# Routing weights spread by DMA instead of TensorE, and the expert layers of a MetaFormer block issued eight experts at a time

**Profile.** One profiled execution on the slowest core, in us unless ns is written; L12 is line 12 of the kernel. 1 busy time (PEld: TensorE's weight loads), 2 busy tenths in 40 slices (PEclk: granted clock), 3 DMA queues, 4 the chain that ended last, 5 costly groups with the idle time before them and its releaser, 6 DMA issues.

```text
span 134.6 us, 2740 instructions
## 1 busy us (share of the span) xinstructions
PE 126.6 (94%) x954; PEld 102.9 (76%) x954; DVE 85.4 (63%) x252; ACT 95.2 (71%) x220; POOL 22.3 (17%) x22
## 2 busy tenths in 40 slices
PE   7999699999999999979999899999999999999970
PEld 7498699999998899957875786776867668677640
DVE  0528899999976986974693099946318072270793
ACT  3357999999984928359994797493984939759400
POOL 4005999300000000230720004000000000000000
PEclk9999999999999999999999999999999999999999
DMA  4779300000000000000000000010000100001001
GB/s 123 227 167 215 100 2 0 0 5 0 0 2 0 5 0 0 5 0 0 0 0 0 5 2 0 2 39 5 0 0 0 39 5 0 0 0 39 0 7 39
DMA packets 3655, 3.48 MB, mean 26 GB/s; under 512 B 978, under 2 KB 3258, under 8 KB 3642
## 3 DMA queue, kind: packets, MB, share of 16 engines
q1 hardware_dynamic: 3264, 3.09, 9.0%
q10 hardware_dynamic: 378, 0.22, 0.6%
HBM read 2.78 MB, written 0.52 MB: 25 GB/s over the span
## 4 chain that ended last, share of the span: by engine, by line
PE 90%; DVE 4%; ACT 2%; issue 2%; POOL 0%; DVEq 0%; ACTq 0%; POOLq 0%
PE PS L911 61%; PE PS L1131 20%; PE PS L1012 3%; PE PS L1049 2%; ACT MS L390 1%; PE PS L1018 1%; DVE SQ L834 1%; PE PS L1035 1%; DVE XP L840 1%; PE PS L1086 1%; PE PS L1089 1%; ACT KR L428 1%; DVE BAND L605 1%; ACT XS L490 0%; DVE MS L657 0%
## 5 line engine op out<-in xcount | busy, mean ns | idle before, releaser
L516 ACT ACTIVATE MS<-PS,B 128x512 f32<-128x512 f32 x48 | 30.1, 694 | 12.3 <-PE PS L911 12.2
L834 DVE SCALAR_TENSOR_TENSOR SQ<-PS,B,BAND 128x256 f32<-128x256 f32 x32 | 14.1, 479 | 28.6 <-ACT XP L499 10.1
L911 PE MATMUL PS<-QP,BAND 128*128 128x120 f32 (+2 forms) x240 | 27.0, 275 | 0.8 <-DVE QP L667 0.8
L911 PEld LDWEIGHTS PS<-QP,BAND 128*128 128x128 f32 x240 | 26.9, 192 | 1.0 <-issue 1.0
L911 PE MATMUL PS<-XS,W1H 128*128 128x512 f32 x64 | 26.7, 416 | 0.7 <-ACT XS L490 0.7
L911 PE MATMUL PS<-XS,W1L 128*128 128x512 f32 x64 | 25.3, 395 | 0.0
L1131 PE MATMUL PS<-MS,W 128*64 128x256 f32 x192 | 22.3, 383 | 0.0
L1131 PEld LDWEIGHTS PS<-MS,W 128*64 128x64 f32 x192 | 13.2, 137 | 7.4 <-issue 0.4
L413 ACT ACTIVATE BAND<-RS,PW 128x80 f32<-128x80 f32 x64 | 17.2, 434 | 0.0
L911 PEld LDWEIGHTS PS<-XS,W1H 128*128 128x128 f32 x64 | 12.1, 189 | 5.3 <-issue 2.1
L840 DVE TENSOR_TENSOR XP<-XP,SQ 128x256 f32<-128x256 f32 x32 | 13.4, 420 | 0.6
(11 more groups left out here) (120 smaller groups left out, 172.6 us busy)
## 6 DMA issues: line engine op xcount, KB each, us to landing
W<-in_w_dram SPq DMA_DIRECT2D x3, 512.0 KB, 6.8
X<-in_x_dram SPq DMA_DIRECT2D x2, 256.0 KB, 3.2
out_dram<-XP SPq DMA_DIRECT2D x4, 128.0 KB, 1.7
VEC<-in_vectors_dram SPq DMA_DIRECT2D x1, 132.0 KB, 3.1
SELF<-in_select_dram ACTq DMA_DIRECT2D x1, 100.8 KB
WQ<-in_w_qkv_dram SPq DMA_DIRECT2D x2, 48.0 KB, 3.4
PW<-in_w_pw_dram SPq DMA_DIRECT2D x1, 96.0 KB, 3.1
CST<-in_consts_dram SPq DMA_DIRECT2D x1, 85.0 KB, 3.3
```

The lines of the kernel that those rows point to most:

```text
L516: act.activation(hidden(n), PS[:, h_bank(n), :], ACT.Gelu, bias=B1[:, k:k + 1]).then_inc(gelu_done, 1)
L834: dve.scalar_tensor_tensor(out=WY[:, e % 2, :], in0=PS[:, y_bank(s, e), N * (e % 2):N * (e % 2) + N], scalar=B2[:, e:e + 1], in1=WB[:, s % ...
L911: return pe.matmul(PS[0:parts, bank, cols[0]:cols[1]], lhsT, rhs, start=start, stop=stop)
```

**Old kernel.**

| what | value |
| --- | --- |
| time, median of 3 runs | 136.04 us (135.68 to 136.23) |
| profiled execution: its own time | 136.38 us |
| profiled execution: span | 134.6 us |
| TensorE matmuls busy (PE) | 126.6 us, 94% of the span |
| ScalarE busy (ACT) | 95.2 us, 71% |
| VectorE busy (DVE) | 85.4 us, 63% |
| GpSimd busy (POOL) | 22.3 us, 17% |
| chain that ended last, share of PE | 90% |
| granted TensorE clock over the span | 1.00 |
| a 256 KB load of x, issue to landing | 3.2 us (median) |
| a 128 KB store of the output, issue to landing | 1.7 us (median) |

**Computes.**

```python
# x: (8, 64, 16, 16) float32
x = x + conv_attention(layernorm_channels(x))     # qkv, depthwise 5x5, grouped 1x1, relu linear attention, proj, BN
t = to_tokens(x)                                  # (8, 256, 64)
xf = layernorm_tokens(t).reshape(-1, 64)
top_w, top_i = top_k(xf @ Wg + bg, 2)
top_w = softmax(top_w)
w_dense = sum(one_hot(top_i, 8) * top_w[..., None], axis=1)      # (2048, 8)
out = 0
for e in range(8):
    h = gelu(xf @ W1[e] + b1[e])                  # 64 -> 256
    out = out + w_dense[:, e:e + 1] * (h @ W2[e] + b2[e])        # 256 -> 64
x = from_tokens(t + out)
```

**Modification.** The one-hot matmuls and their evictions are gone. The routing weights of a pair (16 rows by 256 tokens) are transposed in float32 (`tokens`), copied to the tile WT, written by DMA to a scratch tensor in DRAM, and read back into WB by four DMAs of 256 KB that repeat each row over 64 partitions. The hidden buffers grow from 16 to 32 of 512 columns, placed in MS, QP, VM, KR and two in BAND. TensorE now issues the first layers of all eight experts of a pair, then the second layers of the last four experts of the pair before and of the first four of this pair. Results of the second layer go to three PSUM banks in turn, and in the last pair each expert has a bank of its own; there GpSimd adds experts 0 to 6 and VectorE only expert 7. `tokens(0)` stands ahead of `xt(3)`. In the convolution GpSimd builds bands 0 and 1 (before: band 1), VectorE no longer builds band 0, and the scaling of qkv is shared 8 to 8 between VectorE and ScalarE (before 6 to 10). Left out of the diff: constants, semaphores, and the functions that counted the uses of the shared banks.

```diff
-        HRING, IN_MS = 16, 12
-        hidden_more = late(HRING - IN_MS, PT)
+        homes = [t[:, PT * k:PT * k + PT] for t in (
+            MS[:, :, :].rearrange("p j c -> p (j c)"), QP[:, :, :].rearrange("p g n -> p (g n)"),
+            VM[:, :, :, :, :, :].rearrange("p s h r b v -> p (s h r b v)"), KR[:, :, :, :].rearrange("p s r k -> p (s r k)"),
+            late(2 * PT)) for k in range(t.shape[1] // PT)]
+        HRING = len(homes)
+        assert HRING == 2 * KC * E
...
-            slot = n % HRING
-            return MS[:, :, :].rearrange("p j c -> p (j c)")[:, PT * slot:PT * slot + PT] if slot < IN_MS \
-                else hidden_more[:, slot - IN_MS, :]
+            return homes[n % HRING]
...
-        SCALED_V, SCALED_S = 6, 10
-        ON_POOL = 1
+        SCALED_V, SCALED_S = 8, 8
+        ON_POOL = 2
...
-        Y_BANKS, LAST_Y_BANK = (2, 3), 6
-        MISC = (5, 4)
+        Y_BANKS, LAST_Y_BANKS = (2, 3, 4), (2, 3, 4, 5, 0, 1, 6, 7)
+        TOKEN_BANK = 5
         GATE_BANKS = 1, 4
...
-        def y_bank(s, e):
-
-            return LAST_Y_BANK if s == PAIRS - 1 and e == E - 1 else Y_BANKS[e // 2 % 2]
+        def y_part(s, e):
+
+            bank, at = (LAST_Y_BANKS[e], 0) if s == PAIRS - 1 else (Y_BANKS[(E * s + e) // 2 % 3], N * (e % 2))
+            return bank, at, at + N
...
+        spread = nc.dram_tensor("spread_dram", (PAIRS, 2 * E, N), F32, kind="Internal").ap()
...
-            for s in range(PAIRS):
+
+            def spread_weights(s):
+                sp.wait_ge(wt_read, s + 1)
+                sp.dma_start(spread[s], WT[:, s % 2, :]).then_inc(wt_out, 16)
+                sp.wait_ge(wt_out, 16 * (s + 1))
+                if s >= 2:
+                    sp.wait_ge(y_read, E * (s - 1))
+                for quad in range(2):
+                    for b in range(2):
+                        rows = slice(E * b + QUAD * quad, E * b + QUAD * quad + QUAD)
+                        sp.dma_start(WB[C * b:C * b + C, s % 2, QUAD * quad:QUAD * quad + QUAD, :],
+                                     spread[s, rows, :].unsqueeze(0).broadcast_to([C, QUAD, N]))\
+                            .then_inc(wb_in[s % 2][quad], 16)
+
+            def store(s):
                 sp.wait_ge(out_ready, s + 1)
                 sp.dma_start(out[2 * s:2 * s + 2].rearrange("b c y x -> (b c) (y x)"), outs[:, s, :]).then_inc(stored, 16)
+
+            spread_weights(0)
+            spread_weights(1)
+            store(0)
+            spread_weights(2)
+            store(1)
+            spread_weights(3)
+            store(2)
+            store(3)
...
-            pool.tensor_tensor(*band_factors(ON_POOL), ALU.mult).then_inc(band_p, 1)
+            for g in range(ON_POOL):
+                pool.tensor_tensor(*band_factors(g), ALU.mult).then_inc(band_p, 1)
...
+
+            s = PAIRS - 1
+            pool.wait_ge(tokens_read, PAIRS)
+            for e in range(E - 1):
+                pool.wait_ge(y_read, E * s + e + 1)
+                if e >= 1:
+                    pool.wait_ge(added, e)
+                pool.tensor_tensor(outs[:, s, :], outs[:, s, :], WY[:, e % 2, :], ALU.add).then_inc(added, 1)
...
-            for j in range(6):
+            for j in range(SCALED_S):
                 scale_qkv(j, 1)
-            for j in range(6, 8):
-                for h in range(2):
-                    scale_qkv(j, h)
...
-                act.wait_ge(cst_in, 16)
-                act.activation(PICK[:, :, :, :].rearrange("p e b c -> p (e b) c"),
-                               CST[:, C_ROWS:C_ROWS + 2 * E].unsqueeze(2).broadcast_to([128, 2 * E, C]),
-                               ACT.Copy).then_inc(pick_set, 1)
...
             def read_tokens(s):
-                n = misc_use(s, 0)
-                act.wait_ge(misc_ready, uses_before(n) + 1)
+                act.wait_ge(turned, s + 1)
                 if s >= 2:
-                    act.wait_ge(misc_ready, uses_before(misc_use(s - 1, 0)))
-                act.activation(WT[0:4 * E, s % 2, :], PS[0:4 * E, MISC[n % 2], N:2 * N], ACT.Copy).then_inc(wt_read, 1)
-                act.activation(outs[:, s, :], PS[:, MISC[n % 2], 0:N], ACT.Copy).then_inc(misc_read[n % 2], 1)
-
-            def read_weights(s, ep):
-
-                n = misc_use(s, 1 + ep)
-                act.wait_ge(misc_ready, uses_before(n) + 1)
-                if s >= 2:
-                    act.wait_ge(y_read, E * (s - 2) + 2 * ep + 2)
-                act.activation(WB[:, s % 2, 2 * ep:2 * ep + 2, :].rearrange("p e n -> p (e n)"),
-                               PS[:, MISC[n % 2], :], ACT.Copy).then_inc(misc_read[n % 2], 1)
+                    act.wait_ge(wt_out, 16 * (s - 1))
+                act.activation(WT[:, s % 2, :], PS[0:2 * E, TOKEN_BANK, N:2 * N], ACT.Copy).then_inc(wt_read, 1)
+                act.activation(outs[:, s, :], PS[:, TOKEN_BANK, 0:N], ACT.Copy).then_inc(tokens_read, 1)
...
             high(3)
+            read_tokens(0)
             copy_xs(3)
-            read_tokens(0)
             gelu(0, 7)
-            read_weights(0, 0)
-            gelu(1, 0)
-            read_weights(0, 1)
-            gelu(1, 1)
-            gelu(1, 2)
...
-                gelu(PAIRS - 1, QUAD + k)
-                read_weights(PAIRS - 1, k)
+            for s in range(1, PAIRS):
+                for e in range(E):
+                    gelu(s, e)
+                    if e == (5 if s == 1 else 1):
+                        read_tokens(s)
...
             for j in range(SCALED_V):
                 scale_qkv(j)
-            dve.wait_ge(rs_copied, 3)
-            dve.wait_ge(rs_copied_v, 1)
-            dve.wait_ge(pw_in, 16)
-            bands(0)
             dve.wait_ge(scaled_v, SCALED_V)
             dve.wait_ge(scaled_s, SCALED_S)
-            dve.wait_ge(pads_set, 6)
+            dve.wait_ge(pads_set, 5)
...
+                if h == 1:
+                    dve.wait_ge(rs_copied, 3)
+                    dve.wait_ge(rs_copied_v, 1)
+                    dve.wait_ge(pw_in, 16)
                 if h > 0:
                     bands(3 * h)
                     bands(3 * h + 1)
...
                 for b in range(2):
-                    i = dve.tensor_tensor(WDN[:, pairs, :, b, :], O1.rearrange("p (s b h) e -> p b s h e", b=2, h=2)[:, b],
-                                          O2.rearrange("p (s b h) e -> p b s h e", b=2, h=2)[:, b], ALU.add)
-                link(i)
-                whole = WDN[:, pairs].rearrange("p s h b e -> p (s h) (b e)")
-                parts = WDS[:, pairs].rearrange("p s h k b e -> p k (s h) (b e)")
-                link(dve.tensor_copy(parts[:, 0].bitcast(F32R), whole))
-                dve.tensor_tensor(parts[:, 1].bitcast(F32R), whole, parts[:, 0], ALU.subtract).then_inc(wds_ready, 1)
+                    dve.tensor_tensor(WDN[:, pairs, :, b, :], O1.rearrange("p (s b h) e -> p b s h e", b=2, h=2)[:, b],
+                                      O2.rearrange("p (s b h) e -> p b s h e", b=2, h=2)[:, b], ALU.add)\
+                        .then_inc(wdn_ready, 1)
             def combine(s, ep):
-                for n in (misc_use(s, 0), misc_use(s, 1 + ep)):
-                    dve.wait_ge(misc_read[n % 2], reads_before(n) + 1)
+                dve.wait_ge(tokens_read, s + 1)
+                dve.wait_ge(wb_in[s % 2][2 * ep // QUAD], 32 * (s // 2 + 1))
                 if s >= 1 and ep == 0:
                     dve.wait_ge(out_ready, s)
                 def weigh(e):
-                    dve.scalar_tensor_tensor(out=WY[:, e % 2, :], in0=PS[:, y_bank(s, e), N * (e % 2):N * (e % 2) + N],
+                    bank, at, end = y_part(s, e)
+                    dve.scalar_tensor_tensor(out=WY[:, e % 2, :], in0=PS[:, bank, at:end],
                                              scalar=B2[:, e:e + 1], in1=WB[:, s % 2, e, :], op0=ALU.add, op1=ALU.mult)\
                         .then_inc(y_read, 1)
...
-                if y_bank(s, 2 * ep) == y_bank(s, 2 * ep + 1):
+                if s < PAIRS - 1:
                     dve.wait_ge(w2_done, E * s + 2 * ep + 2)
                     weigh(2 * ep)
                     weigh(2 * ep + 1)
@@ -852,8 +822,12 @@
                 else:
                     for e in range(2 * ep, 2 * ep + 2):
                         dve.wait_ge(w2_done, E * s + e + 1)
+                        if e >= 2:
+                            dve.wait_ge(added, e - 1)
                         weigh(e)
-                        add_up(e)
+                    if ep == E // 2 - 1:
+                        dve.wait_ge(added, E - 1)
+                        add_up(E - 1)
...
-            combine(0, 0)
             read_gates(1)
-            combine(0, 1)
             gaps(1)
             places(1)
-            combine(0, 2)
             softmax(1)
-            for n in range(3, PAIRS * E // 2):
+            for n in range(PAIRS * E // 2):
                 combine(*divmod(n, E // 2))
...
-                    if 3 * h + q == ON_POOL:
-                        pe.wait_ge(band_p, 1)
```

(148 more changed lines are left out.)

1 line of the change is left out of this document (removed).

**Predicted.** TensorE was taken to bound nearly all of the kernel, 90% of the chain that ended last. Terms: -3.7 - 0.6 - 0.6 - 0.9 + 3.0 - 0.5 = -3.3 us, so 132.7 us, range 131.2 to 135.0.

**After the run.** Change in run time: -3.1%.

The changed kernel took 131.84 and 131.90 us, against 136.04 us before: ratio 0.9694, 95% interval 0.9656 to 0.9731, which is 4.2 us. The forecast was 132.7 us. Two more of its executions are left out of this ratio, one of 136.02 us at a granted TensorE clock of 0.969 and one of 313.54 us at 1.00, whose cause is not known because no trace of it exists.

A forecast was written before the change was run, and what follows sets the result against it.

The forecast's parts named there:

- one-hot matmuls gone, 32 x 0.117: TensorE's queue: two one-hot matmuls hold it 0.23 us, so removing all 32 saves 3.7 us.
- band 0 off VectorE, scaling shared evenly: At the start: VectorE's band 0, 0.73 us on the chain, goes to GpSimd, saving about 0.6 us.
- token transposes of the first pair: At 73.69 us: `tokens(0)` ahead of `xt(3)` removes most of TensorE's 0.73 us standstill, saving about 0.6 us.
- GpSimd's adds at the end: After the last matmul: GpSimd adds in about 0.7 us each, cutting the 2.0 us tail to about 1.1; saves 0.9 us.
- TensorE waits for GELUs: First-layer bursts of pairs 1 to 3: GELU takes 0.61 us per half expert, TensorE 0.47 us; costs 3.0 us.
- fewer changes between the layers: On TensorE: fewer switches between first and second layers save 0.5 us.
- The DMAs: Routing weights have some 10 us before VectorE needs them, against an estimated 7 us out and back; likeliest cost nothing.
- weights that come late in every pair: Strongest slower case: weights late by about 2.5 us for four pairs, VectorE then blocking the second layers; 143 us.

**Why the prediction was right in sum, and which terms were wrong.**

The main cause of the 4.2 us is that 32 one-hot matmuls left TensorE's queue: with them and their evictions alone left out of the kernel before, it ran at 0.973 (0.9695 to 0.9764) of its time, 3.7 us faster. The account of the profiled executions up to the last add, from the matmul starts and the chains, without the 0.5 us by which the setup at the start differed, which is not of the change:

| step | forecast us | measured us |
| --- | --- | --- |
| one-hot matmuls gone, 32 x 0.117 | -3.7 | -3.7 |
| band 0 off VectorE, scaling shared evenly | -0.6 | -0.6 |
| token transposes of the first pair | -0.6 | -0.9 |
| GpSimd's adds at the end | -0.9 | +0.1 |
| TensorE waits for GELUs | +3.0 | +1.9 |
| fewer changes between the layers | -0.5 | -1.1 |
| sum | -3.3 | -4.3 |

The last row but one is in part what is left over: the stretch from the first layers after the first token transposes to TensorE's end fell from 55.39 to 52.48 us, 2.9 us, of which the two rows of -3.7 and +1.9 leave -1.1. The forecast's own three waits, 1.3, 1.3 and 0.3 us, are 2.9 and not 3.0 us.

**The removed matmuls.** Said: TensorE bounds the kernel, so each of them is worth the 0.117 us that it holds the queue. Right: without the 32 alone the same stretch was 3.8 us shorter (55.39 to 51.56 us), 0.12 us for each.

**The start.** Said: GpSimd has its two bands ready in time, so VectorE's 0.73 us leaves the chain for 0.6 us. Right: from the end of the setup to the first convolution matmul the time fell from 4.09 to 3.47 us, and rose to 4.09 us again with that step undone. GpSimd took 2.54 us for the two bands and was done at 13.6 us, before TensorE asked at 14.5 us. The even scaling was changed together with the band, and no run separates the two.

**The token transposes: the size about right, the reason wrong.** Said: with the token transposes ahead of the last XS transposes, 0.6 of the 0.73 us in which TensorE stood still go. From the end of the second layers to the next first layer it took 1.92 us before and 0.98 us after, 0.9 us less. But with the old order put back, on TensorE and ScalarE, it took 1.02 us: the order is worth 0.04 us. The 0.73 us were a wait of the token transposes for ScalarE's copy of the last XS, and they went because the changed kernel gives the tokens a PSUM bank of their own and drops that wait. The kernel with both early steps undone was 1.25 us slower by the ratios (0.9786 against 0.9694, with overlapping noise of some 0.7 us), where the trace shows 0.7 us, nearly all of it at the start.

**The tail: wrong.** Said: GpSimd adds 256 columns in 0.7 us, less than TensorE's 0.9 us per expert, so the tail from TensorE's end to the last add shrinks from 2.0 to 1.1 us. It measured 2.15 us. The add itself was sized well, 0.727 us, though the row that was named for it, 1.29 us for 640 columns, gives 0.52 us by proportion, and no source was given for the rest. The 0.14 us between one add and the next was left out, so GpSimd's pace is 0.87 us, the same as TensorE's 0.88 us, and it can't make good a late start. And it does start late: twelve experts' second layers come in one block, VectorE is still adding the pair before, and weighs the last pair's first result at 120.54 us, over a microsecond after it was there. With the adds given back to VectorE the tail was 1.97 us. With the layers in groups of four, where VectorE was idle for 3.27 us ahead of the last pair, the same offload gave a tail of 1.17 us, which is what had been forecast. So the offload can work, and the condition for it, a start in step with TensorE, was missed. On the engine itself, the Trainium skill, GPSIMD Engine Reference, section 4.1 (Engine selection), puts elementwise operations with two inputs at about twice VectorE's time; here 0.727 us stands against 0.421 us on VectorE, a factor of 1.7.

**The bursts: right mechanism, too large.** Said: in the eight-expert bursts of first layers, GELUs at 0.61 us per half expert against TensorE's 0.47 us make it wait 1.3 us in each of two and 0.3 us in one. Measured: 0.8, 0.8 and 0.3 us. Eight GELUs in a row take 4.65 us, 0.58 us each, and not 0.61 us; over the sixteen of a burst that is about 0.4 of the 0.5 us (an estimate from these two numbers). That it is not TensorE's queue that ends a burst is shown by 16 matmuls more in two of them: 1.9 us of work, 0.4 us paid.

**The changes between the layers: undersized.** Said: 0.5 us for fewer of them. Measured: 1.1 us, about 0.35 us for each round trip, of which the kernel now makes three fewer. A single full-width matmul put between two experts' second layers cost 0.44 us instead of 0.117 us, which fits: 16 of them made the kernel 7.1 us longer. The order by eights pays 1.9 us of waiting for 1.1 us of changes; groups of four in the changed kernel pay the changes and a 0.8 us wait for the first combination instead. From the token transposes of the first pair to TensorE's end, groups of four and of eight took 53.5 us alike.

**The DMAs.** Said: some 10 us of slack against an estimated 7 us, nothing paid in the likeliest case; the danger was weights that come late in every pair. Nothing was paid: 1.4 us out and 4.7 us back (medians), and one wait of 0.39 us on VectorE, after which the block of second layers still took 7.06 us, as the next one did. But the slack was smaller than said in the first two pairs: in pair 1 the write was issued at 82.30 us and VectorE asked at 88.30 us, 6.0 us later, and 7.2 us lay between the two in pair 0; in the last two pairs it was 11.2 us. The Trainium skill, DMA: Bandwidth & Descriptors, section Rules for kernel authors, advises to issue a DMA early and to wait on its semaphore late, so that the fixed cost overlaps. The trace agrees: in the last pair the write goes out at 109.33 us, and VectorE uses the weights at 120.54 us without a wait for them.

That the sum came within 0.8 us is luck in part: two misses of about 1 us on each side, the tail against the bursts, cancelled. By the table the sum was short by 1.0 us; the changes between the layers are 0.6 us of that and the transposes 0.3 us.

**What to carry to other kernels.**

Where one engine issues without a gap, price a removed instruction by the distance between starts, not by its busy time; that term came out exact. Price an offload by start-to-start time on the new engine, semaphores included, and check that its first item is handed over in time: an engine that only keeps the pace of the bottleneck hides nothing after a late start. When an instruction moves and its wait is dropped in the same edit, find out which of the two pays: here it was the wait. In this kernel long blocks of one kind of matmul saved 0.35 us per round trip, until the engine that empties their banks became the slower one; the two costs have to be set against each other.

**What the runs showed of the hardware.**

A full matmul of 256 columns (128x128 weights, float32r) cost 0.117 us between its like and 0.44 us between float32 matmuls with 64-column weights, with 0.39 us of idle ahead of its weight load. GpSimd needed 0.14 us from one dependent add of 128x256 to the next (0.727 us busy, 0.87 us from start to start). ScalarE's GELU of 128x512 ran at 0.58 us apiece in a row of eight.
